# Scaling on GpSimd, x1 turned in halves, and one product along w for two chunks, in a fused convolution and spectral layer

## What was changed

GpSimd scales chunks 1 to 31 whole (chunk 0 is still scaled by ScalarE and VectorE); it begins chunk t when chunk t-2 is rounded and the first half of the convolution of chunk t-4 is done. The second pair of blocks is turned like the first, by 64 x 64 transposes of the two partition halves, and a pair is copied to `x1_turned` by one instruction. The product along w is made in every second iteration, for two chunks, from three buffers of `x1_turned`; where the two buffers lie beside each other, one matrix product spans both. The rings `q` and `qs` hold three chunks in place of four, and VectorE waits for the first half of the convolution of chunk t-2 before it writes the shifted rows of chunk t.

```diff
-        q_size = 16 * WP // 2
-        q = area[:, 0:q_size].bitcast(BF16).rearrange("p (g w) -> p g w", g=16)
...
+        q_size = 12 * WP // 2
+        q = area[:, 0:q_size].bitcast(BF16).rearrange("p (g w) -> p g w", g=12)
...
-        x1_turned = area[:, 2 * q_size + FC:2 * q_size + 3 * FC].rearrange("p (s v f) -> p s v f", s=2, v=4)
+        x1_turned = area[:, 2 * q_size + FC:2 * q_size + 4 * FC].rearrange("p (s v f) -> p s v f", s=3, v=4)
...
+        def halves_of(k):
+            c0 = 512 * (k % 4)
+            return ps[k // 4][:, c0:c0 + 1024].rearrange("p (k s m) -> p k s m", k=2, m=64)
+
+        def turned_halves(t, pair):
+            both = x1_turned[:, t % 3, 2 * pair:2 * pair + 2]
+            return both.rearrange("p v (g k m) -> p k (v g) m", g=4, k=2)
...
             pool.wait_ge(quantise_tables_ready, 1)
-            nc.gpsimd.memset(x2[:], 0.0).then_inc(spectrum_cleared, 1)
+            pool.wait_ge(scaled, 1)
+            for t in range(1, T):
+                pool.wait_ge(chunk_landed[t % XS], (t // XS + 1) * 16)
+                if t >= 2:
+                    pool.wait_ge(rounded_done, t - 1)
+                if t >= 4:
+                    pool.wait_ge(conv_half_done, 2 * t - 7)
+                nc.gpsimd.tensor_scalar(scaled_buf[:, t % 2], xslot(t % XS), qtab[:, 0:1],
+                                        qtab[:, 1:2], ALU.add, ALU.mult).then_inc(scaled, 1)
+                if t == 4:
+                    nc.gpsimd.memset(x2[:], 0.0).then_inc(spectrum_cleared, 1)
...
-            def scaled(t):
-                act.wait_ge(chunk_landed[t % XS], (t // XS + 1) * 16)
-                if t >= 2:
-                    act.wait_ge(rounded_done, t - 1)
-                act.activation(scaled_buf[:, t % 2, 0:HF], xslot(t % XS)[:, 0:HF], ACT.Identity,
...
             def turned(t, pair):
                 act.wait_ge(x1_transposed, 2 * t + pair + 1)
-                if t >= 2 and pair == 0:
-                    act.wait_ge(w_transform_done, t - 1)
-                for k in range(2):
...
+                if t >= 3 and pair == 0:
+                    act.wait_ge(w_transform_done, 2 * ((t - 3) // 2 + 1))
+                act.activation(turned_halves(t, pair), halves_of(4), ACT.Copy).then_inc(x1_transposed_copied, 1)
...
             def quantise(t):
-                g0 = 4 * (t % 4)
-                dve.wait_ge(chunk_landed[t % XS], (t // XS + 1) * 16)
-                nc.vector.tensor_scalar(scaled_buf[:, t % 2, HF:2 * HF], xslot(t % XS)[:, HF:2 * HF], qtab[:, 0:1],
-                                        qtab[:, 1:2], ALU.add, ALU.mult).then_inc(scaled_second_half, 1)
...
+                g0 = 4 * (t % 3)
...
+                dve.wait_ge(scaled, t + 1)
...
+                if t >= 3:
+                    dve.wait_ge(conv_half_done, 2 * t - 3)
                 nc.vector.tensor_copy(qs[0:64, g0:g0 + 4, :], q[64:128, g0:g0 + 4, :])
...
             def turn_x1(t, v):
...
-                first = 4 if t < T - 2 else 2 * (t % 2)
+                first = 2 * (t % 2) if t >= T - 2 and v >= 2 else 4
                 for g in range(4):
-                    if v >= 2:
-                        last = nc.tensor.transpose(bank(first + v % 2)[:, 128 * g:128 * g + 128],
-                                                   xslot(t % XS)[:, g * HW + 128 * v:g * HW + 128 * v + 128], id_s[:])
-                        continue
                     for k in range(2):
                         c0 = 256 * (v % 2) + 64 * g
-                        last = nc.tensor.transpose(bank(4 + k)[:, c0:c0 + 64],
+                        last = nc.tensor.transpose(bank(first + k)[:, c0:c0 + 64],
...
             def along_w1(t):
...
-                for v in range(4):
-                    for g in range(4):
-                        last = mm(ps[1][32 * g:32 * g + 32, 1024 + 128 * (t % 4):1024 + 128 * (t % 4) + 128],
-                                  ew_s[:, 32 * v:32 * v + 32], x1_turned[:, t % 2, v, 128 * g:128 * g + 128],
-                                  start=(v == 0), stop=(v == 3))
-                last.then_inc(w_transform_done, 1)
+                first, second = (t - 1) % 3, t % 3
+                calls = [(first, 2)] if first < second else [(first, 1), (second, 1)]
+                c0 = 1024 + 128 * ((t - 1) % 4)
+                for s, n in calls:
+                    for v in range(4):
+                        for g in range(4):
+                            turned = x1_turned[:, s:s + n, v, 128 * g:128 * g + 128]
+                            last = mm(ps[1][32 * g:32 * g + 32, c0:c0 + 128 * n].rearrange("p (s m) -> p s m", m=128),
+                                      ew_s[:, 32 * v:32 * v + 32], turned, start=(v == 0), stop=(v == 3))
+                    c0 += 128 * n
+                last.then_inc(w_transform_done, 2)
...
             for i in range(T + 20):
...
-                if 5 <= i and i - 5 < T:
+                if 5 < i and i - 5 < T and i % 2 == 0:
                     along_w1(i - 5)
```

More of the change, by code:

```diff
@@ L105, in bank @@
             return ps[k // 4][0:p, (k % 4) * 512:(k % 4 + 1) * 512]
-        q_size = 16 * WP // 2
-        q = area[:, 0:q_size].bitcast(BF16).rearrange("p (g w) -> p g w", g=16)
-        qs = area[:, q_size:2 * q_size].bitcast(BF16).rearrange("p (g w) -> p g w", g=16)
+        q_size = 12 * WP // 2
+        q = area[:, 0:q_size].bitcast(BF16).rearrange("p (g w) -> p g w", g=12)
+        qs = area[:, q_size:2 * q_size].bitcast(BF16).rearrange("p (g w) -> p g w", g=12)
         scaled_buf = area[:, 2 * q_size:2 * q_size + FC].bitcast(I16).rearrange("p (s f) -> p s f", s=2)
-        x1_turned = area[:, 2 * q_size + FC:2 * q_size + 3 * FC].rearrange("p (s v f) -> p s v f", s=2, v=4)
-        square_scrap = area[:, 2 * q_size + 3 * FC:2 * q_size + 3 * FC + FC // 2].bitcast(BF16)
+        x1_turned = area[:, 2 * q_size + FC:2 * q_size + 4 * FC].rearrange("p (s v f) -> p s v f", s=3, v=4)
+        square_scrap = area[:, 2 * q_size + 4 * FC:2 * q_size + 4 * FC + FC // 2].bitcast(BF16)
+        def halves_of(k):
[4 more added lines that the diff above has]
+            return both.rearrange("p v (g k m) -> p k (v g) m", g=4, k=2)
         def rows_bank(n):
@@ L203, in build @@
         chunk_stored = [sem(f"chunk_stored{k}") for k in range(XS)]
-        scaled_second_half = sem("scaled_second_half")
+        scaled = sem("scaled")
         rounded_done = sem("rounded_done")
@@ L207, in build @@
         quantise_tables_ready = sem("quantise_tables_ready")
-        scaled_first_half = sem("scaled_first_half")
+        first_chunk_half_scaled = sem("first_chunk_half_scaled")
         conv_half_done = sem("conv_half_done")
@@ L398, in _ @@
             act.activation(col(8), bank(1)[:, 0:1], ACT.Sqrt).then_inc(largest_root_ready, 1)
-            def scaled(t):
-                act.wait_ge(chunk_landed[t % XS], (t // XS + 1) * 16)
-                if t >= 2:
-                    act.wait_ge(rounded_done, t - 1)
-                act.activation(scaled_buf[:, t % 2, 0:HF], xslot(t % XS)[:, 0:HF], ACT.Identity,
-                               bias=qtab[:, 2:3],
-                               scale=qtab[:, 1:2]).then_inc(scaled_first_half, 1)
             def turned(t, pair):
                 act.wait_ge(x1_transposed, 2 * t + pair + 1)
-                if t >= 2 and pair == 0:
-                    act.wait_ge(w_transform_done, t - 1)
-                for k in range(2):
-                    if pair:
-                        last = act.activation(x1_turned[:, t % 2, 2 + k], bank(4 + k), ACT.Copy)
-                        continue
[L419 to L422, removed]
+                if t >= 3 and pair == 0:
+                    act.wait_ge(w_transform_done, 2 * ((t - 3) // 2 + 1))
+                act.activation(turned_halves(t, pair), halves_of(4), ACT.Copy).then_inc(x1_transposed_copied, 1)
             def squared(t):
@@ L456, in _ @@
             act.wait_ge(quantise_tables_ready, 1)
-            scaled(0)
+            act.wait_ge(chunk_landed[0], 16)
+            act.activation(scaled_buf[:, 0, 0:HF], xslot(0)[:, 0:HF], ACT.Identity, bias=qtab[:, 2:3],
+                           scale=qtab[:, 1:2]).then_inc(first_chunk_half_scaled, 1)
             for i in range(T + 20):
                 j = i - (T + 5)
-                if i + 1 < T:
-                    scaled(i + 1)
                 if 6 <= i and i - 6 < T - 1 and (i - 6) % 4 == 3:
@@ L636, in quantise @@
             def quantise(t):
-                g0 = 4 * (t % 4)
-                dve.wait_ge(chunk_landed[t % XS], (t // XS + 1) * 16)
-                nc.vector.tensor_scalar(scaled_buf[:, t % 2, HF:2 * HF], xslot(t % XS)[:, HF:2 * HF], qtab[:, 0:1],
-                                        qtab[:, 1:2], ALU.add, ALU.mult).then_inc(scaled_second_half, 1)
-                dve.wait_ge(scaled_second_half, t + 1)
-                dve.wait_ge(scaled_first_half, t + 1)
+                g0 = 4 * (t % 3)
+                if t == 0:
```

(32 more changed lines are left out.)

## The computation

```python
# x: (8, 32, 512, 512) f32
def _L0_conv_ref(x, weight, bias):           # 3x3, symmetric int8 quantisation by the largest value of the tensor
    qx, sx = _quantize_per_tensor(x)
    qw, sw = _quantize_per_tensor(weight)
    out = lax.conv_general_dilated(qx, qw, window_strides=(1, 1), padding=((1, 1), (1, 1)), ...)
    return out * (sx * sw / (MAXV * MAXV)) + bias.reshape(1, -1, 1, 1)

def _L1_conv_ref(x, R_real, R_imag):         # 16 x 16 low modes of a 2-D Fourier transform, mixed over channels
    xf = jnp.fft.rfft2(x, norm='ortho')
    xc = xf[:, :, ix, :kY]
    y = jnp.einsum('ijab,ejab->eiab', R, xc)
    ...
    return jnp.fft.irfft2(out_f, s=(nX, nY), norm='ortho')

# _gn: group norm, 16 groups of 2 channels
x = x + _L0_conv_ref(_gn(x), L0_conv_weight, L0_conv_bias)
x = x + _L1_conv_ref(_gn(x), L1_conv_R_real, L1_conv_R_imag)
```

## Baseline

| what | value |
|---|---|
| time, median of 3 runs | 1202.34 us (1198.28 to 1202.41) |
| the profiled execution: its time, its span | 1191.63 us, 1189.6 us |
| span of the 8 cores in it | 1179.2 to 1189.6 us |
| busy shares of the whole span | PE 64%, DVE 70%, ACT 65%, POOL 1% |
| 950 to 970 us, a stretch of the chunk loop: busy us of 20.00 | PE 20.00, DVE 19.54, ACT 19.58, POOL 0.00; granted clock 1.00 |
| DMA share in 930 to 950, 950 to 970, 970 to 990 us | 0.97, 0.68, 0.01 |
| VectorE, mean of one in the chunk loop | scaling of a half (L639) 0.804 us, rounding (L644) 0.694 us, each of two row copies (L648, L657) 0.69 us, combining a half (L664) 1.280 us |
| ScalarE, mean of one in the chunk loop | scaling of a half (L406) 1.262 us, squares (L427) 2.010 us, a copy of one bank (L417, L419) 0.60 us |

### Profiler output for the unedited kernel

The page is one execution under the profiler, slowest core; times in us unless marked ns, Lnnn a source line. Parts: engine busy times, 40 slices in busy tenths (PEclk is TensorE's granted clock), DMA queues, the critical chain, the costliest instruction groups (busy, mean ns, idle before and its releaser), DMA issues.

```text
span 1189.6 us, 15352 instructions; the slowest of 8 cores (1179.2 to 1189.6 us)
## 1 busy us (share of the span) xinstructions
PE 755.5 (64%) x6570; PEld 288.0 (24%) x6570; DVE 835.6 (70%) x496; ACT 777.0 (65%) x910; POOL 7.4 (1%) x18
## 2 busy tenths in 40 slices
PE   3565656666666655666566665664989999766600
PEld 0111111111111111111111111111556666631100
DVE  1667686777777677667767677779989996369710
ACT  3677777777777776777777777775889997300000
POOL 2000000000000000000000000000000000000000
PEclk8656675665666666666666567566999999987655
DMA  8999999999999999999999999999799942789999
GB/s 268 342 344 341 340 341 344 339 346 343 344 339 339 340 341 341 340 343 340 342 342 345 340 343 341 338 331 341 244 329 325 326 138 78 242 258 328 339 357 326
DMA packets 35298, 379.68 MB, mean 319 GB/s; under 512 B 4160, under 2 KB 4384, under 8 KB 6304
## 3 DMA queue, kind: packets, MB, share of 16 engines
q1 hardware_dynamic: 30240, 345.09, 86.0%
q10 hardware_dynamic: 4608, 33.56, 7.9%
q0 software_dynamic: 384, 0.08, 0.0%
HBM read 326.27 MB, written 52.43 MB: 318 GB/s over the span
## 4 chain that ended last, share of the span: by engine, by line
DMA 55%; PE 21%; DVE 11%; ACT 6%; issue 2%; SPq 0%; DVEq 0%
DMA ring<-in_x 40%; DMA area<-in_x 11%; PE ps L857 7%; DVE x L524 5%; PE ps L807 4%; ACT ring L383 4%; DMA out<-ring 3%; PE ps L875 3%; PE ps L896 2%; DVE ring L782 2%; PE ps L880 2%; DMA ring<-x_scratch 2%; ACT area L383 1%; DVE x L591 1%; ACT ps L369 1%
## 5 line engine op out<-in xcount | busy, mean ns | idle before, releaser
L524 DVE TENSOR_REDUCE x<-ring 128x1 f32<-128x4096 f32 x98 | 432.8, 4419 | 188.0 <-ACT ring L383 188.0
L807 PE MATMUL ps<-ring,first_s 128*32 128x512 f32 x1600 | 337.1, 982 | 162.6 <-DMA ring<-in_x 162.6
L383 ACT ACTIVATE ring<-ring,x 128x4096 f32<-128x4096 f32 x98 | 363.4, 3709 | 3.2
L369 ACT ACTIVATE ps<-ps 128x512 f32<-128x512 f32 x128 | 74.4, 581 | 134.4 <-PE ps L807 134.1
L524 DVE TENSOR_REDUCE x<-area 128x1 f32<-128x4096 f32 x27 | 119.2, 4419 | 45.2 <-ACT area L383 45.1
L807 PEld LDWEIGHTS ps<-ring,first_s 128*32 128x32 f32 x1600 | 65.8, 147 | 278.9 <-issue 254.8
L829 PE MATMUL ps<-partial_sums,first_s 128*128 128x1 f32 x256 | 63.5, 317 | 109.5 <-ACT ps L369 109.5
L829 PEld LDWEIGHTS ps<-partial_sums,first_s 128*128 128x128 f32 x256 | 52.5, 256 | 318.3 <-ACT ps L369 318.3
L807 PE MATMUL ps<-area,first_s 128*32 128x512 f32 x448 | 93.0, 973 | 42.2 <-DMA area<-in_x 42.2
L857 PE MATMUL ps<-area,weights_q 128*32 128x512 bf16 x1533 | 98.1, 388 | 14.4 <-DVE area L655 5.5
L383 ACT ACTIVATE area<-area,x 128x4096 f32<-128x4096 f32 x27 | 100.1, 3709 | 0.9
(11 more groups left out here) (160 smaller groups left out, 455.6 us busy)
## 6 DMA issues: line engine op xcount, KB each, us to landing
ring<-in_x SPq DMA_DIRECT2D x98, 2048.0 KB, 42.4
area<-in_x SPq DMA_DIRECT2D x27, 2048.0 KB, 42.7
ring<-in_xo SPq DMA_DIRECT2D x32, 1024.0 KB, 10.8
out<-ring ACTq DMA_DIRECT2D x24, 1024.0 KB, 32.3
x_scratch<-ring SPq DMA_DIRECT2D x18, 1024.0 KB, 12.5
ring<-x_scratch SPq DMA_DIRECT2D x10, 1024.0 KB, 18.3
area<-x_scratch SPq DMA_DIRECT2D x8, 1024.0 KB, 10.7
out<-area ACTq DMA_DIRECT2D x8, 1024.0 KB, 46.8
```

Source lines behind the costliest of these rows:

```text
L369: act.activation(bank(n % 3), bank(n % 3), ACT.Identity, accum_out=partial_sums[:, n:n + 1]).then_inc(group_partial_sums_done, 1)
L383: act.activation(gslot(n % NGS), gslot(n % NGS), ACT.Square, bias=st(1, n), accum_out=st(2, n)).then_inc(squares_done, 1)
L524: nc.vector.tensor_reduce(st(3, n), gslot(n % NGS), AXX, ALU.max).then_inc(largest_square_done, 1)
L807: last = mm(bank(n % 3)[32 * g:32 * g + 32, :], negm_s, gslot(n % NGS)[:, j * HW:(j + 1) * HW], start=(j < 4), stop=(j >= 4))
```

## Forecast, written ahead of the run

TensorE was taken to bound the chunk loop; its lighter work, alone worth 11 us, was lost to uneven steps (10.85 us for two chunks against 10.74), with perhaps 2 us gained early. Sum nil: 1202 us, likely 1189 to 1240.

## On the chip

Change in run time: +1.2%.

The changed kernel takes 1217.54 us (median of 4 runs, 1215.50 to 1224.76) against 1202.38 us before (1198.28 to 1202.50). The ratio is 1.0121, 95% interval 1.0079 to 1.0162: slower. The profiled execution took 1215.50 us, its span is 1213.7 us on core 5.

A forecast was written before the change was run, and what follows sets the result against it.

The forecast's parts named there:

- the sum: Whole kernel: TensorE's savings lost to uneven steps, perhaps 2 us gained in the first four chunks; nil in all, 1202 us.
- the strongest way to a slower kernel: Chunk loop: GpSimd's scaling and VectorE's row copies exclude each other; 6.3 us a chunk, about 1230 us; chance of slower 0.36.
- 0.9 us on each of 30 chunks: Loop from half to half: GpSimd's 1.9 us put before a copy makes it 6.3 us, about 1230 us in all.
- GpSimd's 2048 elements: GpSimd's scaling of a chunk: at least 1.9 us, at its memset's rate of 0.965 us for 1040 elements.
- The pair of steps: TensorE's loop: a step without product 4.9 us, one with it 5.97; two chunks about 10.85 us against 10.74 before.
- The quicker transposes: Second pair of transposes on TensorE, turned like the first: 0.64 us in place of 1.02 a chunk.
- its parts of a chunk before: TensorE: two half convolutions of 1.42 us, transposes 1.02 and 0.64, product along w 0.97; given as 5.37 us.
- The product over two chunks: TensorE's product along w, every second step: about 1.85 us in place of two of 0.97 us.
- The first chunks: First four chunks of the loop: taking the scaling off ScalarE and VectorE gains perhaps 2 us.

## Looking back

### Why the prediction was wrong

**The main cause.** The changed kernel took 1217.5 us, 1.2% over the kernel before, because GpSimd's scaling and VectorE's fast copies exclude each other and the change starts both on the same event, a half convolution or the rounding before it, whichever ends last. Of the copies that follow, two get through in nearly every chunk; a third, which every third chunk has since the rings hold three chunks, waits for GpSimd to end and takes 2.25 us in place of 0.55, ten times on each core. TensorE's wait for the combined halves behind it rose from 3.9 to 13.3 us (mean of 8 cores), and the loop over chunks, from the first rounding to the last, from 168.2 to 182.2 us. With GpSimd started after the copies the loop took 169.2 us and the kernel 0.39% more than before. With GpSimd's start left alone and only one 0.29 us copy moved ahead of the event, it took 170.0 us and 0.41% more. GpSimd's scaling put alone into the kernel before, where the copies do not wait for that event, cost nothing clear of the noise (0.22% more, interval -0.07 to 0.51%).

**The step that failed: the sum took nothing for GpSimd beside VectorE.** The prediction named this exclusion, drew it as the strongest way to a slower kernel, and still left it out of the sum, which came to nil: 1202 us. It gave no reason for that but that no run showed the exclusion yet, and the term was the main one: starting GpSimd after the copies took away 13.0 of the 14.0 us by which the loop had grown. The Trainium skill, "SBUF — State Buffer", section "Who interferes with whom", says that whichever of a GpSimd operation and such a VectorE operation starts first keeps the shared ports for its whole instruction. The traces agree for the third copies: 80 of 80 beside GpSimd, on 8 cores, ended after it. By the recorded starts they differ from it for the second copies, which began after GpSimd and passed.

**Its size, where it was named.** 0.9 us on each of 30 chunks, to 1230 us, was put too high, since one copy before every combining was taken to wait. Two back-to-back copies passed (0.69 us each, 152 of 152 second copies of that size); the delay was 1.70 us in one chunk of three, and TensorE's other slack took up a part of it. GpSimd's 2048 elements were put at 1.9 us or more from its memset; undisturbed they took 2.05.

**The pair of steps held.** A step is the time from one first half convolution to the next. The quicker transposes were to be lost again, since a step without a product waits for ScalarE's copies: 4.9 and 5.97 us, 10.85 for two chunks against 10.74 before. With GpSimd out of the way the trace shows 4.82 and 5.87 us, 10.69 for two. The prediction counted both half convolutions at 1.42 us, and its parts of a chunk before add up to 5.47, not 5.37 us; the half ahead of the product takes 1.32 us until the product starts (931.16 to 932.48 us in the profile before), and that is the 0.1 us too much in 5.97. The product over two chunks was put at 1.85 us; it takes 1.90 in one piece and 1.92 in two, so joining the two saves nothing to speak of. Beside the kept-back copies the uneven steps did cost a little: with a product in every step and GpSimd's start left alone the loop took 178.7 us, 3.6 less than in the change.

**The first chunks.** They were to gain 2 us. They lost 3.8 (17.2 to 21.0 us from the first rounding to the fifth): GpSimd keeps VectorE's copies back there as well, and the first convolution waits 8.2 us instead of 5.5. With GpSimd after the copies these chunks still take 19.7 us, for GpSimd's first three scalings run beside the first copies of the first three chunks, which took 2.35 to 2.43 us (24 of 24 on 8 cores). That is 2.5 us of the 0.39% that remain (some 4.6 us); the rest of that loop was 1.5 us shorter than before, and where the other time lies is not settled.

**What the faster loop would have been worth.** With GpSimd after the copies and a product in every step, TensorE waits 0.5 us in all for VectorE and ScalarE from the fifth chunk on, a chunk needs 5.0 us, and the kernel is still no faster than before (ratio 0.9987 to 1.0057): while the DMA engines are full a chunk takes 5.84 us. With most of the loop's stores left out as well, the loop took 155.6 us in place of 173.5 (one run), and TensorE's idle time with no releaser fell from 13.7 to 1.1 us. That its instructions came late behind the transfers is not shown.

### What to carry to other kernels

Before work is moved to GpSimd, list VectorE's fast SBUF-to-SBUF copies, and see which event starts each side: the cost is not GpSimd's busy time but the copy that falls behind its start and what waits for that copy. Start GpSimd on the end of the copies, so that it runs under operations which read PSUM; here the combining kept its 1.27 to 1.29 us beside GpSimd, and the later start was worth 13.0 us of the loop's 14.0. And a hazard that has been named and priced belongs in the sum with its weight, not beside it.

### What the hardware showed that was not expected

- The order of starts in the profile does not decide alone who waits. In the change a second copy of 0.69 us, back to back with the first, began 0.57 to 0.61 us after GpSimd's recorded start and was never kept back (152 of 152); GpSimd's own time then grew from 2.05 to between 3.02 and 3.08 us. A third one began 0.78 us or more after it and always was (80 of 80).
- The distance in time does not decide it either. In the twentieth chunk the first copy began 0.14 to 0.26 us after GpSimd and was kept back (8 of 8, 2.34 to 2.45 us). With GpSimd after the copies, a first copy right behind the rounding began 0.59 to 0.75 us after GpSimd in the first three chunks and was kept back too (24 of 24). Why a copy behind a copy passes and a copy behind the rounding does not is open.
- While the loop's transfers held the DMA share at 0.99, TensorE was busy 16.96 of 20 us with no engine that it waited for; at a share of 0.67, 20.00 of 20.
- A product of 256 columns in 32 instructions took 1.90 us, two of 128 columns in 64 instructions 1.92 us.
